# Switch layer's head: tiles 12 and 13 normalised inside the attention's last steps, TensorE's logits and side tiles in another order

### Which function is being tuned?

```python
x = x + jnp.tanh(g_xattn[0]) * _L0_xattn_ref(_layernorm(x), ctx_1024, ctx_1024)   # windowed attention, 16 heads
# second layer, the switch layer, on the normalised rows xf of the new x:
xf = _layernorm(x).reshape(-1, d)                  # 2048 rows
score = softmax(xf @ Wg + bg)                      # 16 experts
idx, gate = argmax(score), max(score)
pos = sum((cumsum(onehot, axis=0) - 1) * onehot)   # place of the row in its expert's list, kept if below 128
buf[idx, pos] = xf                                 # then relu(buf @ W1 + b1) @ W2 + b2 for each expert
x = x + jnp.tanh(g_ffn[0]) * gathered(y) * gate
# third layer: linear attention, whose keys and values are ctx_1024 @ wk and ctx_1024 @ wv, layer-normalised
# fourth layer: 8 experts, the best two for each row
```

### Which lines change?

- Groups for the root: four of four tiles become three of four and two of two (`NORM_GROUPS`).
- Tiles 12 and 13 get their statistics at the end of step 17 (`NU + 1`) and their shift and normalised rows in step 18 (`NU + 2`) of VectorE's queue; behind the last step only tiles 14 and 15 are left.
- Tile 14 is normalised on VectorE and only tile 15 on ScalarE (`LATE` = 15). The copy of the transposes of tiles 12 and 13 (`keep_turned_vector(6)`) moves in VectorE's queue ahead of the last shift.
- On TensorE `multiply(2)` moves into step 18, ahead of the last unit's second half; `turn(6)` moves ahead of side tile 10's product, `turn(7)` ahead of `multiply(5)`; the transposes of side tile 11 move ahead of the bias transposes; the two `keep_clock` matmuls ahead of the prefix counts go.
- On ScalarE `unstage` moves from ahead of the bias copies to behind them and behind side tile 11's copy.

```diff
+NORM_GROUPS = ((0, 4), (4, 8), (8, 12), (12, 14), (14, 16))
...
-            rows_ln.root(e, 2)
-            rows_ln.root(e, 3)
+            for g in range(2, len(NORM_GROUPS)):
+                rows_ln.root(e, g)
...
                 if n.reg is None and n.c == NU + 1:
                     route.keep_turned_vector(e, 2)
                     route.keep_turned_vector(e, 3)
+                    e.wait_ge(s_xw, 56)
+                    rows_ln.take(e, EARLY, EARLY + 2)
+                    rows_ln.variances(e, 3)
...
+                if c == NU + 2:
+                    rows_ln.shift(e, 3)
+                    route.normalise(e, EARLY, EARLY + 2)
             over_units(e, step)
             e.wait_ge(s_xw, 4 * NU)
-            rows_ln.take(e, EARLY, NT)
-            rows_ln.variances(e, 3)
-            rows_ln.shift(e, 3)
+            rows_ln.take(e, EARLY + 2, NT)
+            rows_ln.variances(e, 4)
+            route.keep_turned_vector(e, 6)
+            rows_ln.shift(e, 4)
...
                     if m.valid():
                         pass2(m, u)
+                    if n.reg is None and n.c == NU + 2 and u == 0:
+                        route.multiply(e, 2)
                     if u == 0 and (m - 1).valid():
                         values(m - 1, 1)
...
     def turn(self, e, u):
-        if 2 * u + 2 <= LATE:
-            e.wait_ge(self.s_ln, 2 * u + 2)
-        else:
+        e.wait_ge(self.s_ln, min(2 * u + 2, LATE))
+        if 2 * u + 2 > LATE:
             e.wait_ge(self.s_la, 2 * u + 2 - LATE)
...
-LATE = NT - 2
+LATE = NT - 1
...
             def route_tensor(e):
                 before.tensor(e)
                 lin.turn(e, IN_START, turned)
-                route.multiply(e, 2)
                 route.multiply(e, 3)
+                route.turn(e, 6)
                 lin.multiply(e, IN_START, products)
                 route.multiply(e, 4)
+                route.turn(e, 7)
                 route.multiply(e, 5)
-                route.turn(e, 6)
-                route.turn(e, 7)
                 route.multiply(e, 6)
                 route.multiply(e, 7)
+                lin.turn(e, IN_FIRST, turned)
                 e.transpose(biases[:, 0, :], route.b1r[:], K["identf"][:])
                 e.transpose(biases[:, 1, 0:ROWS], lin.crow[:], K["identf"][0:ROWS, 0:ROWS]).then_inc(s_b1, 1)
-                lin.project(e, IN_FIRST, IN_ROUTING, turned, products)
-                keep_clock(e, C[:], K, 2)
+                lin.multiply(e, IN_FIRST, products)
                 e.wait_ge(s_r2, AT_OH)
                 e.wait_ge(s_b1, 3)
                 prefix_counts(e, Cv, oh, E0, K["tri"], K["onesb"]).then_inc(s_cn, 1)
...
                 route.normalise_scalar(e, LATE, NT)
                 route.keep_turned_scalar(e, 7)
-                e.wait_ge(lin.s_kr, IN_FIRST)
-                lin.unstage(e)
+                lin.keep_turned(e, copy, IN_FIRST, turned)
                 e.wait_ge(s_b1, 1)
                 e.activation(b1T[:], biases[:, 0, :], ACT.Copy).then_inc(s_b1, 1)
                 e.activation(lin.ccol[:], biases[:, 1, 0:ROWS], ACT.Copy).then_inc(s_b1, 1)
-                lin.keep_turned(e, copy, IN_FIRST, turned)
+                e.wait_ge(lin.s_kr, IN_FIRST)
+                lin.unstage(e)
...
             def route_vector(e):
                 before.vector(e)
-                route.normalise(e, EARLY, LATE)
-                route.keep_turned_vector(e, 6)
+                route.normalise(e, EARLY + 2, LATE)
                 e.wait_ge(route.s_l, NT // 2)
```

More of the change, by code:

```diff
@@ L660, in cols @@
     def cols(self, g):
-        return slice(GT * g, GT * g + GT)
+        return slice(*NORM_GROUPS[g])
     def take(self, e, first, end):
@@ L668, in variances @@
     def variances(self, e, g):
-        e.wait_ge(self.s_st, GT * g + GT)
-        for t in range(GT * g, GT * g + GT):
+        e.wait_ge(self.s_st, NORM_GROUPS[g][1])
+        for t in range(*NORM_GROUPS[g]):
             e.bn_aggr(self.mv[:, t, :], self.stats[:, t, :]).then_inc(self.s_mv, 1)
-        e.wait_ge(self.s_mv, GT * g + GT)
+        e.wait_ge(self.s_mv, NORM_GROUPS[g][1])
         e.tensor_scalar(self.vare[:, self.cols(g)], self.mv[:, self.cols(g), 1], self.eps, None, ALU.add).then_inc(self.s_var, 1)
@@ L717, in normalise @@
     def normalise(self, e, first, end):
-        e.wait_ge(self.norm.s_nm, first // GT + 1)
+        e.wait_ge(self.norm.s_nm, 1 + max(g for g, (t0, _) in enumerate(NORM_GROUPS) if t0 <= first))
         for t in range(first, end):
```

### Where does the old version spend its time?

How to read it: one execution, slowest core, us unless ns; L and a number is a source line. 1 busy time by engine, 2 the same in 40 slices (tenths; PEclk the granted TensorE clock), 3 DMA queues, 4 the chain that set the end, 5 groups by cost and what they waited for, 6 DMA issues and landing times. The chain is left out here.

```text
span 786.1 us, 16260 instructions
## 1 busy us (share of the span) xinstructions
PE 717.5 (91%) x5287; PEld 593.2 (75%) x5287; DVE 372.7 (47%) x1131; ACT 315.2 (40%) x851; POOL 344.2 (44%) x468
## 2 busy tenths in 40 slices
PE   4868999998999999998899976999999999999994
PEld 2435766676666999997666643999999999999994
DVE  3366777887546755444888756122122112212210
ACT  3314666665545333331566520432332233233221
POOL 5123333342116556433378623544554454455322
PEclk9977999999989999999999987999999999999998
DMA  4965666666675999933344447257452442445211
GB/s 142 215 126 105 123 123 123 129 119 123 193 250 188 375 373 374 362 103 123 44 75 62 122 134 255 62 153 220 121 140 52 115 109 47 111 110 152 44 23 15
DMA packets 146935, 114.68 MB, mean 146 GB/s; under 512 B 50561, under 2 KB 138284, under 8 KB 146858
## 3 DMA queue, kind: packets, MB, share of 16 engines
q1 hardware_dynamic: 136586, 100.59, 47.0%
q0 software_dynamic: 10272, 13.13, 7.9%
HBM read 153.02 MB, written 24.40 MB: 226 GB/s over the span
## 5 line engine op out<-in xcount | busy, mean ns | idle before, releaser
L1118 ACT ACTIVATE e_hT<-e_HP,e_col 128x128 f32<-128x128 f32 x312 | 88.8, 368 | 184.4 <-PE e_HP L1082 180.0
L1082 PEld LDWEIGHTS e_HP<-e_rT,w_up 128*128 128x128 f32 x1248 | 146.8, 194 | 2.5 <-DVE e_rT L1130 0.6
L1082 PE MATMUL e_HP<-e_rT,w_up 128*128 128x128 f32 x1248 | 147.2, 277 | 0.3 <-DVE e_rT L1130 0.3
L1094 PE MATMUL e_Y<-w_down,e_hT 128*128 128x256 f32 x624 | 141.0, 379 | 0.0
L1094 PEld LDWEIGHTS e_Y<-w_down,e_hT 128*128 128x128 f32 x624 | 115.6, 190 | 14.1
L1140 DVE TENSOR_TENSOR e_yo<-e_Y,e_b2b 128x256 f32<-128x256 f32 x39 | 16.6, 425 | 220.6 <-PE e_Y L1094 220.6
L1175 POOL DMA_INDIRECT out<-e_yo,d_table x39 | 62.9, 1613 | 127.2 <-DVE e_yo L1143 116.1
L429 DVE TENSOR_REDUCE a_nm<-S 128x2 f32<-128x512 f32 x128 | 83.6, 684 | 42.7 <-PE S L529 42.2
L332 ACT ACTIVATE a_pexp<-S 128x1024 f32<-128x1024 f32 x64 | 64.8, 1016 | 35.8 <-PE S L547 35.4
L527 PE MATMUL S<-a_k,a_q 96*128 96x256 bf16 x256 | 54.0, 286 | 9.4 <-DMA a_k<-scr 5.4
L900 PEld LDWEIGHTS e_HP<-e_rT,w_up 128*128 128x128 f32 x512 | 59.5, 192 | 2.2 <-DVE e_rT L956 1.5
(11 more groups left out here) (339 smaller groups left out, 1211.4 us busy)
## 6 DMA issues: line engine op xcount, KB each, us to landing
w_up<-L_ffn_w_in SPq DMA_DIRECT2D x39, 1024.0 KB
w_down<-L_ffn_w_in SPq DMA_DIRECT2D x39, 1024.0 KB
w_up<-L_ffn_W_in SPq DMA_DIRECT2D x16, 1024.0 KB, 9.6
w_down<-L_ffn_W_in SPq DMA_DIRECT2D x16, 1024.0 KB, 11.8
e_b2b<-L_ffn_b_in SPq DMA_DIRECT2D x55, 128.0 KB, 3.5
scr<-a_parts SPq DMA_DIRECT2D x51, 128.0 KB
a_q<-scr SPq DMA_DIRECT2D x17, 192.0 KB, 3.9
a_k<-scr SPq DMA_DIRECT2D x17, 192.0 KB, 4.3
```

The lines of the kernel that those rows point to most:

```text
L1082: i = e.matmul(HP[r][:, j, :], w1[:, n % WR, k, P * j:P * j + P], rT[:, r, k, :], start=(k == 0), stop=(k == 1))
L1094: i = e.matmul(Y[r][:, 0:D], hT[:, r, j, :], w2[:, n % WR, j, :], start=(j == 0), stop=(j == NJ - 1))
L1118: i = e.activation(hT[:, r, j, :], HP[r][:, j, :], ACT.Gelu, bias=col[:, n % 4, j:j + 1])
```

### How fast was the old version?

| | us |
|---|---|
| median of 3 runs | 779.85 |
| lowest and highest run | 778.89 and 784.18 |
| profiled execution, its own time | 787.87 |
| its span, first to last instruction | 786.1 |
| TensorE busy in it | 717.5 |

### Faster or slower?

The edit saved 0.71% of the run time.

The changed kernel took 777.05 us, the median of 18 executions, beside 782.36 us for 18 of the kernel before: ratio 0.9929, 95% interval 0.9910 to 0.9948, so about 5.5 us less. Two later sets of 12 executions gave 0.9957 and 0.9955, about 3.4 us less each. The forecast was 3.0 us less. The profiled execution took 777.47 us with a span of 775.8, against 787.87 and 786.1 before.

A forecast was written before the change was run, and what follows sets the result against it. The head was taken as a serial chain: last logits, then TensorE's order up to the counts. Product of side tile 11 2.1 us earlier plus clock matmuls 0.85 gave 3.0 off 779.85, so 776.85 us, range 774.4 to 780.6.

The forecast's parts named there:

- Tiles 12 and 13 for nothing: VectorE's early statistics, shift and normalised rows fit into idle time and cost nothing; 1.9 us if that cover were gone.
- The copy that must not come late: VectorE's 0.65 us copy for `turn(6)` fits beside the root; if `turn(6)` came 0.8 later, shift, tile 14 and `turn(7)` slip.
- The logits 1.2 earlier: On TensorE the last logits end sooner, so the bias add starts at 225.0 rather than 226.23, 1.2 us earlier.
- rival B: No gain: clock falls as the last 24 logit matmuls begin, 2.57 us more; 0.1 gained, 779.75 us; chance 0.15.
- Side tile 11 earlier: On TensorE, transposes right behind the logits; transposes to product 0.9 us instead of 1.21, product at 225.7, 2.1 earlier.
- Clock matmuls: The two constant matmuls ahead of the prefix counts on TensorE go, saving 0.85 us.
- ScalarE: `unstage` (2.63 us) moves behind the bias copies, ending at 228.8; costs nothing, next late thing if TensorE gets faster.
- Rival A: Clock stays up in side tile 11's product; ScalarE behind `unstage` limits the gain to 3.8 us, 776.0 us; chance 0.25.
- Rival C: Without clock matmuls the clock stays down past the counts, slowing counts and later products; 781.35 us; chance 0.05.
- The whole moves: The experts' stage, TensorE busy 114.67 of 115 us, shifts as a whole by whatever the head gives up.

The follow-up runs named there:

- e11: The changed kernel run again with no edit, for a further profile; ratio to the kernel before 0.9955.
- e2: The changed kernel run again with no edit, for a second profile; ratio to the kernel before 0.9957.
- e5: The changed kernel with TensorE's and ScalarE's orders of the kernel before, leaving the early rows alone; ratio to the kernel before 1.0015.
- e3: The changed kernel with the two clock matmuls put back ahead of the prefix counts; ratio to the kernel before 0.9946.
- e10: The changed kernel with `turn(7)` behind `multiply(5)` and one clock matmul each ahead of `multiply(6)` and `multiply(7)`; ratio to the kernel before 0.9937.
- e4: The kernel before with only the two clock matmuls taken out; ratio to the kernel before 0.9985.
- e6: The kernel before with only side tile 11's transposes ahead of the bias transposes and `unstage` behind the bias copies; ratio to the kernel before 0.9947.
- e9: The kernel before with one clock matmul ahead of each of logit multiplies 5, 6 and 7; ratio to the kernel before 0.9970.
- e7: The changed kernel with one clock matmul ahead of each of `multiply(5)`, `(6)` and `(7)`; ratio to the kernel before 0.9929.

### Why was the prediction right, and where its sizes were off?

Against side tile 10's first transpose, in us; the forecast is the prediction's times less 217.07:

| step | forecast | e11 | after, first profile |
|---|---|---|---|
| `turn(6)` | 1.5 to its end | 1.03 start, 1.50 end | 1.03 start, 1.50 end |
| `turn(7)`, waiting 0.5 for ScalarE | 4.7 | 4.66, waits 0.48 | 4.67, waits 0.48 |
| bias add | 7.9 | 7.91 | 9.06 |
| side tile 11's product | 8.6 | 8.66 | 10.05 |
| counts | 12.2 | 12.01 | 13.46 |
| first turn of fetched rows | 23.7 | 23.54 | 24.96 |

(e2 differs from the right column by 0.01 at the counts and 0.02 in the last row.)

*Tiles 12 and 13 for nothing.* Right: `multiply(2)` fits at 208.55, and the root of two columns took 0.70. *The copy that must not come late.* Right, and e5 shows the slip that was named, once `turn(6)` comes late. *The logits 1.2 earlier.* Right in order and idle time, and in e11 in size, though 0.4 of it is the half clock at the end of before's own logits and not the order; in two of three profiles the 1.2 shrank to 0.1, since the clock fell within the last 24 matmuls, which took 3.73 instead of 2.6. That is rival B's mechanism, priced there at 2.6 more for all 24 and given 0.15: it came with under half its price, and, as far as four profiles tell (e3 is the fourth), more often than I allowed. *Side tile 11 earlier.* Right: from bias add to product 0.75 (e11) against 1.61 before, that is 0.86 of the 0.9 forecast. *Clock matmuls.* Right: 4.40 from product to counts before, 3.35 to 3.41 after; put back in e3 they cost 0.57, less than the 0.85 of the forecast. *ScalarE.* Right: `unstage` ended at 224.22, before the counts started at 224.79.

*Rival A*, the clock staying up, did not come by itself; made by force in e10 it did, and its bound, ScalarE behind `unstage`, cost nothing: 11.52 from the counts to the fetched rows, as elsewhere. *Rival C* came in e4 alone, in the old order, and whether for its reason is open. *The whole moves*: right, the experts' 115 us look alike, 7.5 us earlier.

The term that was mis-sized is the clock itself. I took the half clock of one profile as the state of the kernel before, and counted 3.0 us against it. The chain gives 1.7 to 3.2 in the profiles, the times 3.4 to 5.5; over all executions it is 2.8 at equal clock, and some 2 us more go with TensorE's mean clock, 0.9711 against 0.9671. I had this gain as rival A only in part. That the forecast median of 776.85 lies so near to the first measured 777.05 is partly luck: the forecast was taken off a median of three that was 2.5 us below that of 18.

It stays open in which executions and how often each head loses the clock, since an execution without a profile shows only its mean, and what makes the mean clock of the changed kernel higher. It is also open whether e6's part alone is as good as the whole.

### What carries over to other kernels?

Measure a serial head from its own first instruction, and look at where the granted clock lies in both profiles before putting a difference of spans down to an edit; here 5.7 of 10.3 us lay ahead of it. When a row is moved earlier, follow each engine's queue behind it: the early rows paid only together with the transposes that fed the copy in front of them. The clock can fall in a run of narrow matmuls without a pause (0.65 on average from 216 to 222). One wide matmul in front of every eight stood beside a full clock in two profiles (e9, e10), and in a third (e7) the clock fell just behind them: look at more than one profile before trusting such a remedy.

### What did the runs show of the hardware?

The moment at which the clock falls is not fixed by the program. Before and e9 run the same instructions up to the head and have the same wait of 3.03 us on TensorE that ends at about 42 us. From 40 to 44 the clock is 0.64 in before and 1.00 in e9; in e9 it is 0.50 from 52 to 56. In the head it fell at 225.4 in before, towards the end of the last 16 logit matmuls, and in the changed kernel at 217.8 within the last 24 in the first profile, behind them at 221.4 in e11.

A gapless run of 16-column matmuls counts as busy (2.90 of 2.90 us in e4 from 220.6 to 223.5) and yet had the clock down, at 0.59 in that stretch. A logit matmul slows nearly as much as the clock: in e5 the last 16 ran wholly at the half clock and took 3.44 us, at the full clock 16 took 1.86. Side tile 11's product took 1.79 us to the next start at the full clock (e9) and 3.55 at the half (before).
